# End of the Mamba block: from a stage of its own into the first experts stage

**Profiler page.** How to read it: one execution, slowest core, us unless ns; L and a number is a source line. 1 busy time by engine, 2 the same in 40 slices (tenths; PEclk the granted TensorE clock), 3 DMA queues, 4 the chain that set the end, 5 groups by cost and what they waited for, 6 DMA issues and landing times. The chain is left out here.

```text
span 5958.5 us, 78395 instructions
## 1 busy us (share of the span) xinstructions
PE 4925.5 (83%) x18188; PEld 2218.1 (37%) x18188; DVE 4624.8 (78%) x6459; ACT 3641.0 (61%) x5758; POOL 3846.9 (65%) x2069
## 2 busy tenths in 40 slices
PE   4488888888888588888988888509999877699998
PEld 4233333333333233333333333204444344344444
DVE  7499999999999599999999999754444355565664
ACT  3577777777777477777777777304544466444444
POOL 5599999999999499999999999760000011022222
PEclk7699999999999799999999999759999899899999
DMA  8133333333333133333333333100000000000000
GB/s 223 54 98 96 94 103 96 94 98 100 95 95 100 51 97 103 96 94 98 98 96 96 101 95 97 59 28 0 0 0 0 1 0 0 12 6 5 5 6 6
DMA packets 223024, 386.80 MB, mean 65 GB/s; under 512 B 45240, under 2 KB 46457, under 8 KB 222934
## 3 DMA queue, kind: packets, MB, share of 16 engines
q1 hardware_dynamic: 222934, 385.75, 21.8%
HBM read 374.64 MB, written 11.01 MB: 65 GB/s over the span
## 5 line engine op out<-in xcount | busy, mean ns | idle before, releaser
L872 DVE TENSOR_TENSOR_SCAN m_hs<-m_dA,m_dBu 128x512 f32<-128x512 f32 x2048 | 2370.5, 1210 | 85.7 <-POOL m_dBu L612 52.7
L612 POOL TENSOR_TENSOR m_dBu<-m_dtu,m_Bs 128x1024 f32<-128x1024 f32 x1024 | 2383.4, 2363 | 24.7 <-POOL m_dtu L604 24.2
L754 ACT ACTIVATE m_dA<-m_dt,m_decay 128x512 f32<-128x512 f32 x2048 | 1367.0, 685 | 726.9 <-DVE m_hs L872 725.8
L1008 PE MATMUL m_Y<-m_hC,ident 128*128 128x512 f32 x3072 | 1522.5, 619 | 46.1 <-DVE m_yg L889 46.1
L1430 ACT ACTIVATE f_hid<-f_h_ps 128x1024 f32<-128x1024 f32 x512 | 525.1, 1026 | 697.1 <-PE f_h_ps L1703 687.7
L881 DVE TENSOR_TENSOR m_hC<-m_hs,m_Cb 128x1024 f32<-128x1024 f32 x768 | 922.9, 1202 | 17.6 <-PE m_Cb L994 14.7
L1008 PEld LDWEIGHTS m_Y<-m_hC,ident 128*128 128x128 f32 x3072 | 601.3, 198 | 538.9 <-issue 448.0
L1703 PE MATMUL f_h_ps<-f_xc,f_w1s 64*128 64x512 f32 x2048 | 661.6, 681 | 0.1
L1574 DVE TENSOR_TENSOR f_xc<-f_xT,f_c_ps 128x512 f32<-128x512 f32 x384 | 263.6, 686 | 502.5 <-PE f_c_ps L1694 488.3
L622 POOL TENSOR_TENSOR m_hC_pool<-m_hs,m_Cs 128x1024 f32<-128x1024 f32 x256 | 605.7, 2366 | 30.9 <-PE m_Y L1015 30.9
L994 PE MATMUL m_Cb<-m_parts,m_pick 96*128 96x512 bf16 x768 | 304.6, 397 | 286.6 <-DVE m_hC L881 286.1
(11 more groups left out here) (257 smaller groups left out, 6986.6 us busy)
## 6 DMA issues: line engine op xcount, KB each, us to landing
m_Bs<-m_b_rows SPq DMA_DIRECT2D x1024, 256.0 KB, 3.3
m_Cs<-m_c_rows SPq DMA_DIRECT2D x256, 256.0 KB, 3.5
ids<-in_id_syscall SPq DMA_DIRECT2D x16, 512.0 KB
ids<-in_id_opcode SPq DMA_DIRECT2D x16, 512.0 KB
ids<-in_id_event SPq DMA_DIRECT2D x16, 256.0 KB
ids<-in_id_fault SPq DMA_DIRECT2D x16, 256.0 KB
ids<-in_id_transition SPq DMA_DIRECT2D x16, 256.0 KB
kept_h<-h SPq DMA_DIRECT2D x16, 256.0 KB, 6.3
```

Source lines behind the costliest of these rows:

```text
L612: nc.gpsimd.tensor_tensor(dBu[n % RING][:], dtu[:], Bs[n % LOADED][:].unsqueeze(1).to_broadcast([P, NC, S]), ALU.mult).then_inc(dbu_ready, 1)
L754: nc.scalar.activation(dA[:, i % SLOTS, :], dt[k][:, c, :], ACT.Exp, scale=decay[:, c, n:n + 1]).then_inc(da_ready, 1)
L872: nc.vector.tensor_tensor_scan(hs[n % RING][:, c, :], dA[:, i % SLOTS, :], dBu[n % RING][:, c, :], 0.0, ALU.mult, ALU.add).then_inc(scan_d ...
L1008: last = nc.tensor.matmul(Y[:, c, :], net.ident[:], hC[place[n] % 2][:, c, :], start=(n == BY_VECTOR[0]), stop=False)
```

**Starting point.**

| | us |
|---|---|
| median of 3 runs | 5960.93 |
| lowest, highest | 5955.81, 5964.4 |
| the profiled execution, its own time | 5960.27 |
| its span in the profile | 5958.5 |
| TensorE (PE) busy | 4925.5 (83%) |
| VectorE (DVE) busy | 4624.8 (78%) |
| ScalarE (ACT) busy | 3641.0 (61%) |
| GpSimd (POOL) busy | 3846.9 (65%) |

**Computes.**

```python
h = h + _L0_attn_ref(_layernorm(h, axis=-1), ...)   # the Mamba block
h = h + _L0_ffn_ref(_layernorm(h, axis=-1), ...)    # the first experts block

def _L0_attn_ref(x, ...):
...
        h = rms_norm(h, normf_w)
        return layer_norm(h, post_g, post_b)

def layer_norm(x, g, b):
    m = jnp.mean(x, -1, keepdims=True)
    v = jnp.mean((x - m) ** 2, -1, keepdims=True)
    return (x - m) * jax.lax.rsqrt(v + EPS) * g + b

def rms_norm(x, w):
    return x * jax.lax.rsqrt(jnp.mean(x * x, -1, keepdims=True) + EPS) * w

def _L0_ffn_ref(x, Wg, bg, W1, b1, W2, b2):
    B, S, D, H, E, K = (8, 2048, 64, 256, 8, 2)
    gate_scores = jnp.einsum('bsd,ed->bse', x, Wg) + bg
    topk_scores, topk_idx = jax.lax.top_k(gate_scores, K)
    topk_probs = jax.nn.softmax(topk_scores, axis=-1)
    combine = jnp.sum(topk_probs[..., None] * jax.nn.one_hot(topk_idx, E, dtype=x.dtype), axis=-2)
    out = jnp.zeros_like(x)
    for e in range(E):
        h = jax.nn.relu(jnp.einsum('bsd,hd->bsh', x, W1[e]) + b1[e])
        y = jnp.einsum('bsh,dh->bsd', h, W2[e]) + b2[e]
        out = out + combine[..., e:e + 1] * y
    return out
```

**Modification.** The stage `mamba_end_stage` and its call are taken out. The first experts stage does the same arithmetic: rows 0 to 2 as one group before its first row, and from then on, while row r runs, row r + 3, one row at a time, at the steps that `ENDING_VECTOR` and `ENDING_SCALAR` name. The kept rows are loaded by that stage, the first three in one transfer. The allocations of its tiles and semaphores are left out below. `ending` is true in the first experts stage alone.

```diff
--- before.py
+++ after.py
@@ -1089,151 +1089,16 @@
             rows(pe, first, body)
 
 
-def mamba_end_stage(net, X):
...
 LEAD = 2
+ENDING = 3
+ENDING_VECTOR = {"sum_x": 1, "centre_x": 3, "sum_c": 5, "scale_c": 7}
+ENDING_SCALAR = {"square_x": 1, "square_c": 4}
 
 
...
@@ -1329,8 +1212,28 @@
             body(B - 2, 0, True, True, False)
             body(B - 1, 1, True, False, False)
 
+        def ends(r):
+            return ending and not (isinstance(r, int) and r + ENDING >= B)
+        def turn_of(r):
+            return r - (ENDING - 1)
+        def group(tile, n):
+            return tile[:, 0:n * T]
+        def rows_of_H(r, n):
+            return net.H[:, bass.ds(r, n)].rearrange("p b t d -> p (b t) d")
+        def end_vec(k, n):
+            return end_affine[:, k, :].unsqueeze(1).to_broadcast([P, n * T, D])
         @block.sync
         def _(sp):
+            if ending:
+                for j, vector in enumerate(("normf_w", "post_g", "post_b")):
+                    sp.dma_start(end_affine[:, j, :], t[vector].partition_broadcast(P)).then_inc(end_loaded, 16)
+                sp.dma_start(kept_first[:], net.kept_h.ap()[:, 0:ENDING].rearrange("p b t d -> p (b t) d")).then_inc(first_loaded, 16)
...
+            if ending:
+                def load_kept(r, k):
+                    src = net.kept_h.ap()[:, bass.ds(r, 1)].rearrange("p a t d -> p (a t) d")
+                    sp.dma_start(kept[k][:], src).then_inc(kept_loaded[k], 16)
...
@@ -1354,12 +1272,41 @@
 
         @block.gpsimd
         def _(pool):
+            if ending:
+                nc.gpsimd.memset(end_half[:], -0.5).then_inc(end_set_up, 1)
             nc.gpsimd.memset(half[:], -0.5).then_inc(set_up, 1)
             nc.gpsimd.memset(pick[:], 0.0).then_inc(set_up, 1)
             for k in range(2):
                 nc.gpsimd.memset(xT[k][:], 1.0).then_inc(set_up, 1)
                 nc.gpsimd.memset(combT16[k][:], 0.0).then_inc(set_up, 1)
             pool.wait_ge(set_up, SET_UP)
+            def root_x(e, n):
+                wait_all(pool, pool_passed, (ssq_ready, e + 1))
+                nc.gpsimd.tensor_scalar(group(rstd_x, n), group(total_x, n), 1.0 / D, EPS, ALU.mult, ALU.add).then_inc(mean_x_step, 1)
+                pool.wait_ge(mean_x_step, e + 1)
+                nc.gpsimd.tensor_tensor(group(rstd_x, n), group(rstd_x, n), group(end_half, n), ALU.pow).then_inc(rstd_x_ready, 1)
+            def root_c(e, n):
+                wait_all(pool, pool_passed, (var_c_ready, e + 1))
+                nc.gpsimd.tensor_scalar(group(rstd_c, n), group(total_c, n), 1.0 / D, EPS, ALU.mult, ALU.add).then_inc(mean_c_step, 1)
+                pool.wait_ge(mean_c_step, e + 1)
+                nc.gpsimd.tensor_tensor(group(rstd_c, n), group(rstd_c, n), group(end_half, n), ALU.pow).then_inc(rstd_c_ready, 1)
+            def end_row(e, r, n, kept_rows):
+                st = Steps(pool, w_step, e * W_STEPS)
+                wait_all(pool, pool_passed, (w_ready, e + 1))
+                st.then(nc.gpsimd.tensor_tensor(group(w, n), group(w, n), end_vec(1, n), ALU.mult))
+                st.then(nc.gpsimd.tensor_tensor(group(w, n), group(w, n), end_vec(2, n), ALU.add))
+                nc.gpsimd.tensor_tensor(rows_of_H(r, n), kept_rows, group(w, n), ALU.add).then_inc(ended, 1)
+            if ending:
+                pool.wait_ge(end_set_up, 1)
+                pool.wait_ge(end_loaded, 48)
+                root_x(0, ENDING)
+                root_c(0, ENDING)
+                pool.wait_ge(first_loaded, 16)
+                end_row(0, 0, ENDING, kept_first[:])
             pool.wait_ge(loaded, 16 * LOADS)
 
             def inverse_root(r):
@@ -1397,8 +1344,15 @@
             def body(r, k, back, more, norm, turn=0):
                 if final:
                     keep_x(r, k)
+                if ends(r):
+                    root_x(turn_of(r + ENDING), 1)
                 if norm:
                     inverse_root(r + 2)
+                if ends(r):
+                    root_c(turn_of(r + ENDING), 1)
+                    wait_all(pool, pool_passed, (kept_loaded[1 - k], (r + ENDING) * 8 - (8 if k == 0 else 16)))
+                    end_row(turn_of(r + ENDING), r + ENDING, 1, kept[1 - k][:])
                 if final and back:
                     store_row(r - 1, 1 - k, turn)
 
@@ -1422,6 +1376,19 @@
             act.wait_ge(set_up, SET_UP)
             act.sem_inc(hid_ready, 2)
 
+            def square_x(e, r, n):
+                if not (isinstance(e, int) and e == 0):
+                    act.wait_ge(ssq_ready, e)
+                nc.scalar.activation(group(sq_x, n), rows_of_H(r, n), ACT.Square).then_inc(sq_x_ready, 1)
+            def square_c(e, n):
+                act.wait_ge(cen_v_ready, e + 1)
+                if not (isinstance(e, int) and e == 0):
+                    act.wait_ge(var_c_ready, e)
+                nc.scalar.activation(group(sq_c, n), group(cen_v, n), ACT.Square).then_inc(sq_c_ready, 1)
             def relu(r, i):
                 s = r * Q + i
                 act.wait_ge(h_ready, s + 1)
@@ -1457,6 +1424,9 @@
                 nc.scalar.copy(yT[:], y_ps[:]).then_inc(yT_ready, 1)
 
             def first():
+                if ending:
+                    square_x(0, 0, ENDING)
+                    square_c(0, ENDING)
                 copy_xT(0, 0)
                 weigh(0)
                 copy_combT(0, 0)
@@ -1464,6 +1434,10 @@
             def body(r, k, back, more, norm):
                 for i in range(Q):
                     relu(r, i)
+                    if ends(r) and i == ENDING_SCALAR["square_x"]:
+                        square_x(turn_of(r + ENDING), r + ENDING, 1)
+                    if ends(r) and i == ENDING_SCALAR["square_c"]:
+                        square_c(turn_of(r + ENDING), 1)
                     if back and i == EXPERT_SCALAR["yT"]:
                         copy_yT(r - 1)
                     if more and i == EXPERT_SCALAR["exp"]:
@@ -1479,6 +1453,45 @@
 
         @block.vector
         def _(dve):
+            def sum_x(e, n):
+                dve.wait_ge(sq_x_ready, e + 1)
+                if not (isinstance(e, int) and e == 0):
+                    dve.wait_ge(mean_x_step, e)
+                nc.vector.reduce_sum(group(total_x, n), group(sq_x, n), axis=AX).then_inc(ssq_ready, 1)
+            def centre_x(e, r, n):
+                st = Steps(dve, end_step, e * END_STEPS)
+                shape = [P, n * T, D]
+                dve.wait_ge(rstd_x_ready, e + 1)
+                st.then(nc.vector.tensor_tensor(group(v, n), rows_of_H(r, n), group(rstd_x, n).unsqueeze(2).to_broadcast(shape), ALU.mult))
+                st.then(nc.vector.tensor_tensor(group(v, n), group(v, n), end_vec(0, n), ALU.mult))
+                st.then(nc.vector.reduce_sum(group(total_v, n), group(v, n), axis=AX))
+                nc.vector.scalar_tensor_tensor(group(cen_v, n), group(total_v, n).unsqueeze(2).to_broadcast(shape), -1.0 / D, group(v, n),
+                                               ALU.mult, ALU.add).then_inc(cen_v_ready, 1)
+            def sum_c(e, n):
+                dve.wait_ge(sq_c_ready, e + 1)
+                if not (isinstance(e, int) and e == 0):
+                    dve.wait_ge(mean_c_step, e)
+                nc.vector.reduce_sum(group(total_c, n), group(sq_c, n), axis=AX).then_inc(var_c_ready, 1)
+            def scale_c(e, n):
+                dve.wait_ge(rstd_c_ready, e + 1)
+                dve.wait_ge(cen_v_ready, e + 1)
+                if not (isinstance(e, int) and e == 0):
+                    dve.wait_ge(ended, e)
+                nc.vector.tensor_tensor(group(w, n), group(cen_v, n), group(rstd_c, n).unsqueeze(2).to_broadcast([P, n * T, D]),
+                                        ALU.mult).then_inc(w_ready, 1)
+            if ending:
+                dve.wait_ge(end_loaded, 48)
+                sum_x(0, ENDING)
+                centre_x(0, 0, ENDING)
+                sum_c(0, ENDING)
+                scale_c(0, ENDING)
             dve.wait_ge(loaded, 16 * LOADS)
             dve.wait_ge(set_up, SET_UP)
             st = Steps(dve, made, 0)
@@ -1502,6 +1515,8 @@
             def centre(r):
                 st = Steps(dve, ln_step, r * LN_STEPS, dve_passed)
                 h = row_of_H(r)
+                if ending:
+                    wait_all(dve, dve_passed, (ended, max(r - 1, 1) if isinstance(r, int) else r - 1))
                 st.then(nc.vector.reduce_sum(total[:], h, axis=AX))
                 st.then(nc.vector.scalar_tensor_tensor(cen[:], total[:].unsqueeze(2).to_broadcast(full), -1.0 / D, h,
                                                        ALU.mult, ALU.add))
@@ -1612,6 +1627,14 @@
 
             def body(r, k, back, more, norm):
                 for i in range(Q):
+                    if ends(r) and i == ENDING_VECTOR["sum_x"]:
+                        sum_x(turn_of(r + ENDING), 1)
+                    if ends(r) and i == ENDING_VECTOR["centre_x"]:
```

(38 more changed lines are left out.)

**Effect.** Faster: a run takes 2.5% less time than it did.

The changed kernel takes 5812.52 us (median of 4 runs, 5808.63 to 5816.18) against 5962.66 us for the kernel before in the same comparison, a ratio of 0.9746 with a 95% interval of 0.973 to 0.9763: 150 us less. Its profiled execution took 5816.18 us, with a span of 5814.4 us, which is 144.1 us under the span before.

What follows compares the result with a forecast made beforehand. The removed stage was bound by a dependent chain with TensorE idle, the experts stage by TensorE. 5960.9 - 168.3 + 10.0 (opening rows) + 6 (other 29 rows) = 5808.6 us; predicted 5809, range 5798 to 5838.

Steps and rivals of the forecast that it cites:

- the stage's whole stretch of 168.3 us: Mamba end stage, first square to first experts instruction: dependent VectorE, ScalarE, GpSimd passes with TensorE idle; all 168.3 us come off.
- the opening group: Rows 0 to 2 ahead of the experts stage's first work: first centring 27.1 us in instead of 17.1, costing 10.0 us.
- the other 29 rows: Row ends beside TensorE in the experts stage: VectorE's idle time holds their passes; 6 us put for waits.
- The allowance of 0.2 us a row: Square and sum of squares ahead of the split fit; 0.2 us a row, 6 us, for what else they wait on.
- The strongest way to a slower kernel: In-order engines put each row's 7 us chain in front of TensorE: 203 us, about 6006 us; slower given 0.02.

**Why the prediction was right.**

The main cause: the end of the Mamba block was a chain of dependent passes that ran alone and held 168.0 us (without it, and without its work, the kernel took 5792.65 us against 5960.62). Done row by row in the idle time of VectorE, ScalarE and GpSimd beside a TensorE that was busy for 97% of the stretch already (664.1 of 683.0 us), the work of 29 rows costs 8.6 us (the changed kernel took 5812.52 us, and 5803.92 with only rows 0 to 2 ended), and the opening three rows cost 11.3 us (5803.92 against 5792.65). That leaves 148 us, where the first comparison gave 150. The three terms are differences of the same medians, so their sum proves nothing by itself; the 2 us are those by which the medians of the kernel before differ between two comparisons (5962.66 and 5960.62). That the order of the pieces does it, and not the idle share alone, is shown by the same instructions put at one step: 6005.03 us. Where the Trainium skill's page "Perfetto Trace Analysis", section "Optimization Strategy", speaks of regimes with different most-contended engines, it says that interleaving them may help; this case agrees, with 168 us of one regime shrunk to 20 in the other.

Point by point:

- That the stage's whole stretch of 168.3 us comes off: right, 168.0 us.
- That the opening group costs 10.0 us: nearly right in size (the first up product came 10.8 us later into the stage, and the kernel with only this group took 11.3 us more than the one with none of the work), wrong in its make-up. I had three quarters of a four-row chain, 21 us, behind 6.1 us of loads, and the first centring of the experts stage right behind it, at 27.1 us into the stage. The loads took 5.4 us and the chain 19.2, so it was done at 24.7 us: the 28.1 us of the four-row group held work of the next group as well, such as its root of 2.91 us, which ran on GpSimd ahead of the first group's second root. The centring waited until 28.0 us for VectorE's own set-up, which took 8.7 us instead of 4.0, because its casts and a small addition had met the GpSimd passes and took 1.96, 1.71 and 1.84 us instead of 0.42, 0.23 and 0.23. The step that failed is the count of only the chain as the end of that stretch. 2.4 us too much for the chain and 3.3 us left out for the set-up nearly cancelled, and that is luck. That the set-up's place is what costs the 3.3 us is read from the trace; no run moved it.
- That the other 29 rows cost 6 us: 8.6 us. The allowance of 0.2 us a row came out at 0.20 us, 5.8 us in all, but by chance, for it was put at the square and the sum of squares ahead of the split (the gate weights cut into parts, which a matmul then turns). They fitted there with 0.3 us to spare, though the square took 0.41 us and not 0.3. The wait was at the turn of y, the matmuls that bring a row's result back: they write the bank that holds the next row's gates, so TensorE waits until VectorE has read those, and four centring passes of the row's end stood ahead of that reading. With these passes behind the gate work, and nothing else changed, the rows took 21.37 and 23.02 us again, where the changed kernel has 21.57 and 23.23, and the kernel took 5804.5 us. The rest goes with the granted clock: a row takes 1.65 us longer when part of its matmuls run at the lower level, and in the profiled executions such rows came 19 times, against 16 in the kernel before and 15 in the one with only rows 0 to 2 ended. The four more are 6.6 us, but the profiled execution of the changed kernel was the slowest of its four; by the medians 8.6 - 5.8 leaves 2.8 us for them, and the scatter of the runs does not settle it further.
- The strongest way to a slower kernel, each row's chain of 7 us in front of TensorE, 203 us in all and about 6006 us: not in this kernel, but it is real. With all pieces of a row's end put at one step the same instructions took 6005.03 us. The near agreement of the numbers is no proof of the sum: against the rows of the kernel before, half of it was TensorE's idle time, 100 us more, and half its busy time, 107 us more at a granted clock of 0.83 instead of 0.96.

What stays open: why the long rows come in about two of three in the changed kernel, which has the 0.2 us gap, and in every second one in the kernels without it. That they go together is seen in one profiled execution each of the changed kernel and of four others (the kernel before, and those without the Mamba end, with only rows 0 to 2 ended, and with the centring moved); the cause was not tried.

**What to carry to other kernels.**

Work with idle engines beside a saturated one is free only if the order in each engine lets it be: give each piece of a dependent chain a step of its own, far enough apart that its round trip is over when the engine comes to the next piece, and behind whatever the saturated engine waits for. The busy shares told that there was room; where a piece stood decided between 150 us won and 44 us lost. What opens a stage stays in front (11.3 us here; a shorter opening group was not tried), so see also what the other engines have to do in the meantime.

**What the runs showed of the hardware.**

VectorE and GpSimd slow each other, and by very different amounts for different passes. In the stage of its own, two VectorE passes and one GpSimd pass over four rows took these times in its eight groups (duration ns min/median/max):

```profile
L1206 DVE TENSOR_TENSOR e_v<-e_v,e_affine x8: 1225/3244/3245, 3836.8 to 3971.0; 128x1024 f32<-128x1024 f32 x8
L1207 DVE TENSOR_REDUCE e_total<-e_v x8: 1220/1220/1222, 3838.1 to 3974.3; 128x16 f32<-128x1024 f32 x8
L1164 POOL TENSOR_TENSOR e_w<-e_w,e_affine x8: 2337/3098/3098, 3852.6 to 3987.5; 128x1024 f32<-128x1024 f32 x8
```

The sum along the rows (TENSOR_REDUCE) kept its 1.22 us in all eight, while the pass that reads two tensors went from 1.23 us, in the first group, which ran with no GpSimd pass beside it, to 3.24 with one. The GpSimd pass took 3.10 us beside VectorE and 2.34 in the last group, alone. In the second group the VectorE pass started at 3853.52 us, the GpSimd pass beside it ended at 3855.68, and the VectorE pass 1.08 us after that, so its longer time looks like a wait for the other's end. The Trainium skill's page "SBUF — State Buffer", section "Who interferes with whom", says that VectorE's casts can enter a mode that holds a pair of ports shared with GpSimd for the whole instruction, that instructions with two inputs in SBUF contend with GpSimd instructions that read SBUF, and that TENSOR_REDUCE never contends on trn2. The trace agrees: the casts at the opening of the changed experts stage lasted about as long as the GpSimd pass beside them (1.96 and 1.71 us beside passes of 1.80 and 1.86, and 0.42 and 0.23 alone), and the sums along the rows never changed. In the rows of the changed kernel the order keeps the engines apart, for VectorE waits there for the row that GpSimd finishes: the same kinds of pass over one row took 0.42 us each, at their median. In the kernel with all pieces at one step, small passes met GpSimd's in each of 27 rows:

```profile
L1545 DVE TENSOR_TENSOR f_mark<-f_mark,f_order x27: 586/591/596, 3930.4 to 4695.8; 128x32 f32<-128x32 f32 x27
L1550 DVE TENSOR_TENSOR f_mark<-f_mark,f_best x27: 665/668/672, 3932.1 to 4697.4; 128x32 f32<-128x32 f32 x27
```

In the changed kernel the same two took 0.19 and 0.18 us.

TensorE's granted clock did not stay up in a stage where the engine is idle for only 0.6 us of a 21.4 us row: in the kernel before, every second row dips to the lower level for part of its matmuls (four up products took 2.32 us at 4236.38 us, and 1.23 in the row ahead) and takes 1.65 us more. With idle stretches of 3.4 us a row, in the kernel with all pieces at one step, the mean clock of the stretch was 0.83, where it was 0.96 before.
